# Local-attention stage of a fused AdaLN block: PE's products in another order, the rotation's add on GpSimd instead of VectorE

### What does this kernel compute?

```python
def _layer(x, wqkv, qs, ksc, wo, lg, lb, w1, b1, w2, b2):
    h = shift_token(x)
    qkv = h @ wqkv
    q, k, v = jnp.split(qkv, 3, axis=-1)
    q, k, v = (to_heads(q), to_heads(k), to_heads(v))
    q = l2norm(q) * qs
    k = l2norm(k) * ksc
    q, k = rotary_xpos(q, k)          # u = q*cos, w = rotate_half(q)*sin, then u + w
    o = local_attention(q, k, v)      # each window looks at itself and the one before
    x = x + o.transpose(0, 2, 1, 3).reshape(b, n, INNER) @ wo
    h = layernorm(shift_token(x)) * lg + lb
    a, g = jnp.split(h @ w1 + b1, 2, axis=-1)
    return x + (a * gelu(g)) @ w2 + b2

h = layernorm(x) * (1 + ca) + sa
x = x + ga * attention(h)             # 16 heads, 2048 tokens, full softmax
h = layernorm(x) * (1 + cb) + sb
for l in range(2):
    h = _layer(h, ...)
return x + gb * h
```

### Which lines change?

Six things move. (1) The add of the two halves of the rotation, of 128x1024 elements, goes from DVE to POOL, behind POOL's inverse norm of the same window. (2) PE projects V one body later, for window n+2, ahead of the output projection of n-1; the prologue no longer projects it for the third window. (3) PE transposes q and k of n+2 behind the scores of n+1 and the first values of n, no longer ahead of them. (4) PE projects q and k of n+3 behind the second transposes of probabilities, no longer ahead of the first values. (5) DVE scales q and k of n+2 by the inverse norm behind the residual add and the second reciprocal of n, no longer ahead of them. (6) ACT squares q and k of n+3 behind its copy of the second transposed probabilities, and reads V of n+2 ahead of its copy of the values' output.

```diff
--- before.py
+++ after.py
@@ -781,6 +781,11 @@
                     pool.wait_ge(ss_done, n * 2 + 2)
                     pool.tensor_tensor(rnorm[:], ssc[:], minus_half[:, 0:1].broadcast_to([P, 2 * LHEADS]), ALU.pow).then_inc(rn_done, 1)
 
+                def rotate_add(n):
+
+                    pool.wait_ge(ru_done, n * 2 + 1)
+                    pool.tensor_tensor(qk_u[:], qk_u[:], qk_w[:], ALU.add).then_inc(ru_done, 1)
+
                 def scale_probs(n, it):
                     pool.wait_ge(lrcp_done, n * ITEMS + it + 1)
                     hs = slice(it * IH, (it + 1) * IH)
@@ -789,6 +794,7 @@
                 def pool_prologue():
                     for w in range(3):
                         inverse_norm(n0 + w)
+                        rotate_add(n0 + w)
                     scale_probs(n0, 0)
 
                 def split_low(k):
@@ -802,6 +808,7 @@
                         scale_probs(n + 1, 0)
                     if left >= 3:
                         inverse_norm(n + 3)
+                        rotate_add(n + 3)
                     if part is not None:
                         split_low(part)
                 windows(pool, pool_prologue, pool_window)
@@ -996,7 +1003,6 @@
                     act.wait_ge(vl_full, n0 + 2)
                     window_high((0, 3), 1)
                     square(n0 + 2)
-                    read_values(n0 + 2, 2)
                     exp_item(n0, 0)
 
                 def act_window(b, i, r):
@@ -1010,13 +1016,13 @@
                         read_turned(n + 2, r + 2)
                     if left >= 1:
                         exp_item(n + 1, 0)
+                    read_probs(n, 1)
                     if left >= 3:
                         square(n + 3)
-                    read_probs(n, 1)
+                    if left >= 2:
+                        read_values(n + 2, r + 2)
                     act.wait_ge(ol_full, n + 1)
                     act.activation(oL[:].rearrange("p m n -> p (m n)"), psum[:, OL_B, :], ACT.Copy).then_inc(ol_read, 1)
-                    if left >= 3:
-                        read_values(n + 3, r + 3)
                     if part is not None:
                         split_high(part)
                 windows(act, act_prologue, act_window)
@@ -1269,11 +1275,6 @@
                                                    tab[:, a, 1:2, dst].broadcast_to([P, LHEADS, 32]), ALU.mult)
                     op.then_inc(ru_done, 1)
 
-                def rotate_add(n):
-
-                    dve.wait_ge(ru_done, n * 2 + 1)
-                    dve.tensor_tensor(qk_u[:], qk_u[:], qk_w[:], ALU.add).then_inc(ru_done, 1)
-
                 def rotate_norm(n):
 
                     dve.wait_ge(ru_done, n * 2 + 2)
@@ -1308,15 +1309,12 @@
                                       scales[:].rearrange("p t d -> p (t d)").unsqueeze(1).broadcast_to([P, WINDOWS, 4 * DH]), ALU.mult).then_inc(rot_ok, 1)
                     dve.wait_ge(rot_ok, l + 1)
                     rotate_start(n0, 0)
-                    rotate_add(n0)
                     rotate_norm(n0)
                     window_low(n0 + 2, (0, 2), 0)
                     rotate_start(n0 + 1, 1)
-                    rotate_add(n0 + 1)
                     rotate_norm(n0 + 1)
                     window_low(n0 + 3, (0, 3), 1)
                     rotate_start(n0 + 2, 2)
-                    rotate_add(n0 + 2)
                     item_max(n0, 0)
                     item_rcp(n0, 0)
 
@@ -1329,11 +1327,11 @@
                 def dve_window(b, i, r):
                     n, left = n0 + b * WINDOWS + i * SLOTS + r, windows_left(b, i, r)
                     item_max(n, 1)
-                    if left >= 2:
-                        rotate_norm(n + 2)
                     if left < ALL_WINDOWS - 1:
                         residual(n - 1, window_at(b, i, r, -1))
                     item_rcp(n, 1)
+                    if left >= 2:
+                        rotate_norm(n + 2)
                     if left >= 1:
                         item_max(n + 1, 0)
                     if left >= 4:
@@ -1342,7 +1340,6 @@
                         item_rcp(n + 1, 0)
                     if left >= 3:
                         rotate_start(n + 3, window_at(b, i, r, 3)[1])
-                        rotate_add(n + 3)
                     if left == 0:
                         residual(n, window_at(b, i, r))
                 windows(dve, dve_prologue, dve_window)
@@ -1745,7 +1742,6 @@
                         project_v(n0 + w, w)
                         turn_qk(n0 + w)
                     project_qk(n0 + 2, 0)
-                    project_v(n0 + 2, 0)
                     pe.wait_ge(zp_ok, l + 1)
                     local_scores(n0, 0, 0, first=True)
 
@@ -1753,18 +1749,18 @@
                     n, left = n0 + b * WINDOWS + i * SLOTS + r, windows_left(b, i, r)
                     local_scores(n, r, 1, first=opens_batch(b, i, r))
                     turn_probs(n, 0)
+                    if left >= 2:
+                        project_v(n + 2, r % 2)
                     if left < ALL_WINDOWS - 1:
                         local_out(n - 1)
+                    if left >= 1:
+                        local_scores(n + 1, r + 1, 0, first=opens_batch(b, i, r, 1))
+                    local_values(n, r, 0)
                     if left >= 2:
                         turn_qk(n + 2)
-                    if left >= 1:
-                        local_scores(n + 1, r + 1, 0, first=opens_batch(b, i, r, 1))
+                    turn_probs(n, 1)
                     if left >= 3:
                         project_qk(n + 3, (r + 1) % 2)
-                    local_values(n, r, 0)
-                    turn_probs(n, 1)
-                    if left >= 3:
-                        project_v(n + 3, (r + 1) % 2)
                     local_values(n, r, 1)
                     if left == 0:
                         local_out(n)
```

### Where does the old version spend its time?

How to read it: one execution, slowest core, us unless ns; L and a number is a source line. 1 busy time by engine, 2 the same in 40 slices (tenths; PEclk the granted TensorE clock), 3 DMA queues, 4 the chain that set the end, 5 groups by cost and what they waited for, 6 DMA issues and landing times.

```text
span 4644.1 us, 67290 instructions
## 1 busy us (share of the span) xinstructions
PE 4351.6 (94%) x25496; PEld 2560.7 (55%) x25496; DVE 3295.5 (71%) x4434; ACT 2175.5 (47%) x3523; POOL 2707.8 (58%) x1205
## 2 busy tenths in 40 slices
PE   7999999999999999999999999858999897999898
PEld 5445454554554545545545545426777665777665
DVE  6777877777777777777787787476666455666455
ACT  5445444444444444444444444315666443666442
POOL 2867767667666676676676776804454332454332
PEclk8999999999999999999999999979999998999999
DMA  2000000000000000000000000010000100000001
GB/s 79 6 11 13 8 11 5 16 11 6 11 15 6 11 6 16 11 5 11 15 6 11 13 8 7 1 59 1 1 1 0 38 1 19 1 1 1 1 1 37
DMA packets 81401, 55.73 MB, mean 12 GB/s; under 512 B 48532, under 2 KB 71016, under 8 KB 81128
## 3 DMA queue, kind: packets, MB, share of 16 engines
q1 hardware_dynamic: 81128, 51.92, 4.2%
HBM read 30.66 MB, written 4.19 MB: 8 GB/s over the span
## 4 chain that ended last, share of the span: by engine, by line
PE 44%; POOL 25%; issue 12%; DVE 11%; ACT 7%; POOLq 1%; DMA 1%; SPq 0%; DVEq 0%; ACTq 0%
POOL accp L770 21%; PE psum L1521 8%; PE psum L1533 8%; PE psum L1668 5%; PE psum L1488 4%; PE psum L1798 2%; PE psum L1714 2%; PE psum L1728 2%; ACT lp L967 2%; POOL accp L766 2%; PE psum L1811 2%; DVE accd L1176 2%; PE psum L1465 2%; PE psum L1705 2%; PE psum L1473 1%
## 5 line engine op out<-in xcount | busy, mean ns | idle before, releaser
L770 POOL TENSOR_TENSOR accp<-accp,prob 128x1024 f32<-128x1024 f32 x704 | 1768.6, 2512 | 492.2 <-ACT prob L921 414.2
L921 ACT ACTIVATE prob<-psum 128x1024 f32<-128x1024 f32 x1024 | 1020.5, 1025 | 1462.7 <-PE psum L1521 1374.6
L1153 DVE TENSOR_REDUCE mx<-psum 128x1 f32<-128x512 f32 x1984 | 1277.2, 685 | 347.3 <-PE psum L1488 298.8
L1533 PE MATMUL psum<-prob,vv 128*64 128x512 f32 x4096 | 992.9, 606 | 0.0
L1488 PE MATMUL psum<-kh,qh 64*128 64x512 f32 x2048 | 492.2, 470 | 56.7 <-DVE mx L1153 48.6
L1533 PEld LDWEIGHTS psum<-prob,vv 128*64 128x64 f32 x4096 | 248.6, 136 | 490.1 <-issue 420.4
L787 POOL TENSOR_TENSOR lp<-lp,lrcp 128x1024 f32<-128x1024 f32 x128 | 242.6, 1895 | 451.7 <-DVE lrcp L1293 451.7
L1488 PEld LDWEIGHTS psum<-kh,qh 64*128 64x128 f32 x2048 | 205.0, 184 | 522.9 <-DVE mx L1153 442.2
L1521 PE MATMUL psum<-nm,one 64*128 64x512 f32 x2048 | 429.1, 408 | 14.1 <-ACT prob L921 6.5
L1521 PE MATMUL psum<-qh,kh 64*128 64x512 f32 x2048 | 412.3, 391 | 0.0
L1521 PE MATMUL psum<-qh,kl 64*128 64x512 f32 x2048 | 412.0, 391 | 0.0
(11 more groups left out here) (197 smaller groups left out, 6797.3 us busy)
## 6 DMA issues: line engine op xcount, KB each, us to landing
kl<-kl SPq DMA_DIRECT2D x64, 256.0 KB, 3.8
wqk<-L_attn_Wq SPq DMA_DIRECT2D x64, 64.0 KB, 2.1
rot_l<-const_rot SPq DMA_DIRECT2D x2, 2048.0 KB, 9.0
out<-lpT SPq DMA_DIRECT2D x32, 128.0 KB, 1.7
wqkv_l<-L_ffn_wqkv SPq DMA_DIRECT2D x4, 768.0 KB, 10.4
w_l<-L_ffn_w SPq DMA_DIRECT2D x4, 618.0 KB
wqk<-L_attn_Wk SPq DMA_DIRECT2D x32, 64.0 KB, 2.0
wv_p<-L_attn_Wv SPq DMA_DIRECT2D x16, 128.0 KB, 2.3
```

Of the source, the lines that this page charges most:

```text
L770: pool.tensor_tensor(acc_p[cp][:], first[:], prob[kt % PRING][:], ALU.add).then_inc(pool_sum, 1)
L921: act.activation(prob[t % PRING][:], psum[:, S_BANK + 2 * (t % 2):S_BANK + 2 * (t % 2) + 2, :].rearrange("p a b -> p (a b)"), ACT.Exp, sca ...
L1153: dve.tensor_reduce(mx4[:, e, qt, c:c + 1], ps, AX_X, ALU.max).then_inc(ring_free, 1)
L1533: mm = pe.matmul(psum[j * DH:(j + 1) * DH, O_BANK, :], vv[:, kt, s * DH:(s + 1) * DH], prob[t % PRING][:, j * T:(j + 1) * T], start=(kt == ...
```

### How long did it take before?

| | us |
|---|---|
| time, median of 3 (lowest to highest) | 4652.0 (4646.07 to 4656.42) |
| the profiled execution: its own time, its span | 4646.07, 4644.1 |

### Did it help?

The kernel now needs 1.5% more time.

| | us |
|---|---|
| before, median of 4 (lowest to highest) | 4649.89 (4646.07 to 4656.42) |
| after, median of 4 | 4718.75 (4717.35 to 4722.87) |
| ratio, 95% interval | 1.0148 [1.0131, 1.0166] |
| profiled execution, span before and after | 4644.1 and 4721.0 |

What follows compares the result with a forecast made beforehand. PE, full in windowed attention, was to stall in a loop through DVE and POOL: 78 us for the bodies and 4 for the rest gave 4734 us, range 4688 to 4770; faster 0.07, same 0.05, slower 0.88.

Steps and rivals of the forecast that it cites:

- PE has no room, and DVE's freed time returns nothing: Windowed attention: PE busy 98.55 of 100 us; moving the add off DVE returns at most about 0.1 us a body.
- The multiply comes late behind the reciprocal, PE stalls 0.7 to 1.7 us a body: Windowed body: multiply starts near 8.0 us, transposed q and k ready at 9.0 to 10.0, PE wants them after 8.3.
- its 5.25 us from the projection's end to the add: Kernel before: from the q/k projection's end to the start of the rotation's add, 3300.22 to 3305.45, taken as 5.25 us.
- 1.3 us a body over 60 bodies, 78 us: Windowed attention bodies: PE's stall taken as 1.3 us each over some 60 bodies, 78 us, from 42 to 100.
- A few us for the prologues and the splits, 4 us: Prologues trade 1.4 us of V projection for three slower adds each; weight splits delay a few bodies; 4 us together.

### Why the slowdown was foreseen, and where its terms were off

**The main cause.** PE does the same work but now waits, 0.96 us in a plain body. The change puts the projection of q and k at the end of a body. From there a loop runs into the next body: the square and rotary products of DVE, the row maximum, the exponentials, the reciprocal, the multiply by the inverse norm and POOL's scaling, PE's transposes, and the next projection. One turn takes 15.3 us, where a body took 14.5 before, with PE busy for nearly all of it. Three runs price its links. With the 1.22 us add put back on DVE, inside the loop, and the new order kept, a body grew from 15.3 to 16.4 or more and the kernel to 4804.45 us. With the multiply cut to one head of 16 a body fell to 14.65 us and the kernel took 4672.69 us. With the multiply reading one input from PSUM, so that POOL's scaling beside it kept its 1.89 us, the body was 15.02 us and the kernel took 4691.91 us. So 46 of the 69 us hang on that 1.2 us multiply: 27 by its queueing with POOL, 19 by its length in the loop. The other 23 us stayed with the multiply cut short: in the first bodies of each layer, in the bodies with a weight split, and as some 0.15 us in every plain body.

**PE has no room, and DVE's freed time returns nothing.** Right. PE was busy 98.55 of 100 us before; with the loop made short the best body of the new order was 14.65 us, over the 14.49 of the kernel before.

**The multiply comes late behind the reciprocal, PE stalls 0.7 to 1.7 us a body.** Right in kind, and near in size: PE waits 0.96 us a body, 0.8 of it new. The step had two things wrong, though. It had the multiply start 8.0 us into the body and its result ready at 9.0 to 10.0 (its own terms, 8.0 and at least 1.2, give 9.2 at the least, and its 5.25 us from the projection's end to the add is 5.23); the multiply started at 7.4 and ended at 8.65. From the start of the row maximum to that of the scaling it took 3.87 us from the kernel before, where ACT copied transposed probabilities ahead of the exponentials; in the changed kernel that stretch took 3.46 us. And it let DVE's multiply be stretched to as much as 2.0 us beside POOL's scaling. In plain bodies, three apart, the multiply started about 0.09 us ahead and kept its 1.23 us; the scaling took 2.89 us for 1.90. PE waited 0.30 us for the multiply and 0.66 for the scaling, a wait that the prediction doesn't name. The Trainium skill, page "SBUF — State Buffer", section "SBUF: two separate sides", says that a DVE operation with two SBUF inputs and a GpSimd operation that reads SBUF share one pair of ports, which the first to start holds to its end. The traces agree, but for 0.15 us: beside the multiply from SBUF the scaling took 2.89 us, beside the same multiply with one input in PSUM 1.89.

**1.3 us a body over 60 bodies, 78 us.** Too much for plain bodies, which lost 0.7 to 0.8 us; some 40 of them make about 31 us.

**A few us for the prologues and the splits, 4 us.** Too little. The first three gaps between squares of the two layers grew by 6.2 and 4.8 us. POOL takes 2.35 us for the add that DVE did in 1.22, behind its inverse norm, and that is the growth of the first two of the gaps: 3.8 and 2.5 us, and 3.4 and 2.6 with the add on POOL and the old order. The third gap grew by 2.5 and 2.3 us, and by 3.3 and 2.5 with the new order and the add on DVE, so that part belongs to the order. The 16 bodies with a weight split grew by 0.8 to 1.6 us each, some 21 us, in 12 of them because DVE's multiply waits out POOL's split (up to 2.25 us for 1.23) and POOL's scaling then waits out the multiply (2.87 for 1.90).

**Not in the prediction: four bodies of 17.8 to 17.9 us.** In three POOL's scaling started first, and they cost about 2.6 us each beyond their neighbours. The fourth, with a weight split, had the waits of its neighbours, but PE ran at a lower clock behind them, which cost 1.6 us. Together that is some 9 us. The term for the bodies was too large and the one for the rest too small, and they cancelled for the most part. That the forecast of 4734 us came within 15 us of 4718.75 is luck in that respect.

**Which part of the change is at fault.** The order: alone it cost 156 us, some 32 of them in 21 bodies with stretches at a lower clock. The add on POOL alone cost 45 us in the old order, yet with the new order it gives 86 back: it takes 1.22 us out of the loop on DVE, and four bodies in place of 21 have a stretch at a lower clock. Putting the multiply back ahead of the reciprocal, with the add left on POOL, doesn't mend the order: that took 4767.68 us, as the residual add behind the multiply then came late and PE waited 1.25 us a body for the bank it frees. With the q/k projection, its transposes, its squares and the multiply put back and V left in its new place PE waited 1.1 us a body for a copy of probabilities, and the kernel took 4717.73 us. What stays open is how the 156 us divide between the late q/k projection, its late transposes and the late multiply, as no run moves one of them alone from the old order, and whether an order with a late q/k projection exists that keeps PE filled; none was tried beyond these.

### What carries over to other kernels?

In a pipeline over bodies with a full engine, sum the loop, not the waits: from the last product of one body through the other engines back to the same product of the next. If that sum exceeds the full engine's work, every link in it costs its full length, and moving one to a slower engine can pay (here 86 us), while the same move in the old order, where PE waited for the loop only 0.2 us a body, cost 45 us. Before moving an operation between VectorE and GpSimd, or to another place on one, look which operation of the other engine with SBUF inputs will run beside it, and charge the second of the two with nearly the whole rest of the first. Before moving a projection away from between transposes and the products that read their copy, ask what will hide the copy.

### What did the hardware show?

Where DVE's multiply had both inputs in SBUF, the rest of the first operation was paid by the second, but for about 0.15 us, in both directions: 2.89 for 1.90 us by POOL's scaling 0.09 us behind DVE's multiply of 1.23, 2.80 for 1.23 by the multiply 0.17 us behind the scaling, 2.64 for 1.23 by the multiply 0.07 us behind a split of 1.62.

I had not expected the clock. After an idle of 2.1 us PE's work ran at a lower clock for a while. The stretch from 3990 us, in the body of 17.85 us, was granted 0.57 of full speed on average, with the transposes at 1.91 us for eight, against 1.09:

```profile
3990.00:3994.00 4.00, 3.89 (x18) 3.79 (x19) 1.58 (x4) 2.10 (x7) 0.00 (x0) 0.57 0.01 2
```

In the run with the add back on DVE the idles of 1.56 and 0.65 us in a body were followed by a stretch at 0.51, near the 1.2 of 2.4 GHz, in about every third body (21 of 62), though a body with like idles just before (1.62 and 0.66) kept its transposes at 1.09 us. Those long bodies took 18.0 us against 16.5: behind the first three gaps of a layer all 21 were granted 0.90 or 0.91 from square to square, and every other body 1.00. In the changed kernel eight bodies with a weight split had idles of about 1.2 and 0.66 us. Behind them PE was granted 0.80 and then 0.65 in one, which took 17.77 us where its neighbours took 16.17 to 16.20 at 1.00. So a stall of a full TensorE can cost more than its length, here about 1.5 us on top, and not every time.
